# Slot-0 padding writes of a routed expert layer: one DMA-issuing queue or two

## The diff under test

The padding of slot 0 is written for experts 0 to 7 by SP and for experts 8 to 15 by ScalarE, on its own queue. ScalarE waits for `pad_ready`, issues its eight writes, and only then preloads the Gelu table. Slot 1's padding stays with SP. Both queues count on the same semaphore, and SP waits for all sixteen as before.

```diff
@@ SP
-            def pads(s):
-                for e0 in range(0, E, 4):
+            def pads(s, experts):
+                for e0 in experts:
                     sp.load(ends, base_i[0:1, s, e0:e0 + 4])
...
-            pads(0)
+            pads(0, range(0, E // 2, 4))
             sp.wait_ge(table_ready, 1)
...
-            pads(1)
+            pads(1, range(0, E, 4))
...
@@ ScalarE
             exponent_of_logits(A)
+            ends = [act.alloc_register(f"end{i}") for i in range(4)]
+            act.wait_ge(pad_ready, 1)
+            for e0 in range(E // 2, E, 4):
+                act.load(ends, base_i[0:1, 0, e0:e0 + 4])
+                for i, r in enumerate(ends):
+                    e = e0 + i
+                    start = act.snap(r, min_val=e * REGION, max_val=e * REGION + N)
+                    act.dma_start(routed[0][bass.ds(start, P), :], pad_row[:]).then_inc(pad_in[0], 16)
             act.preload_act_table(ACT.Gelu)
             act.wait_ge(table_ready, 1)
```

## The computation

```python
# x: (8, 1024, 128) float32
x = _layernorm(x + attn(x, ...))                # softmax attention, one head
logits = x_flat @ Wr + br                       # 16 experts
topk_w, topk_idx = top_k(softmax(logits), 2)
topk_w = topk_w / sum(topk_w)
h = einsum('nc,ech->neh', x_flat, W1) + b1      # each token, its two experts
h = gelu(_layernorm(h, g1, be1))
expert_out = einsum('neh,eho->neo', h, W2) + b2
x = _layernorm(x + sum(expert_out[topk_idx] * topk_w))
```

## Baseline

| what | value |
|---|---|
| time, median of 3 executions | 624.89 us (623.83 to 627.11) |
| the profiled execution's own time | 623.79 us |
| its span in the profile | 622.0 us |
| PE busy (TensorE matmul) | 502.7 us, 81% |
| DVE busy (VectorE) | 450.5 us, 72% |
| ACT busy (ScalarE) | 362.1 us, 58% |
| POOL busy (GpSimd) | 336.7 us, 54% |
| padding writes of slots 0 and 1 into `routed_rows` | 32, 66.0 KB each, all on SP's queue, 1.8 us median to landing |

### Profiler output for the unedited kernel

How to read it: one execution, slowest core, us unless ns; L and a number is a source line. 1 busy time by engine, 2 the same in 40 slices (tenths; PEclk the granted TensorE clock), 3 DMA queues, 4 the chain that set the end, 5 groups by cost and what they waited for, 6 DMA issues and landing times.

```text
span 622.0 us, 12383 instructions
## 1 busy us (share of the span) xinstructions
PE 502.7 (81%) x2976; PEld 393.1 (63%) x2976; DVE 450.5 (72%) x2249; ACT 362.1 (58%) x868; POOL 336.7 (54%) x369
## 2 busy tenths in 40 slices
PE   4889999999999999999985148889899268888730
PEld 3677777787776877778763036777777156666520
DVE  2667788988888888888988616767776087878780
ACT  2456666766567665666654245766666067777740
POOL 0010215745556554665666740777777526667775
PEclk9999999999999999999997559988898678998655
DMA  6300001000011000110051354555332045545310
GB/s 178 117 1 3 0 1 36 32 23 27 28 35 36 23 23 28 36 35 28 27 166 41 112 132 102 156 144 133 103 101 65 21 113 149 139 138 146 96 45 1
DMA packets 54677, 43.84 MB, mean 70 GB/s; under 512 B 10825, under 2 KB 48409, under 8 KB 54608
## 3 DMA queue, kind: packets, MB, share of 16 engines
q1 hardware_dynamic: 45392, 25.98, 15.8%
q0 software_dynamic: 9216, 17.07, 8.2%
HBM read 22.73 MB, written 22.35 MB: 72 GB/s over the span
## 4 chain that ended last, share of the span: by engine, by line
PE 43%; DVE 15%; issue 13%; POOL 12%; SPq 6%; ACT 5%; DMA 3%; ACTq 1%; POOLq 0%; DVEq 0%
PE value_sum L565 8%; POOL partial_rows L454 8%; PE turned L545 8%; PE scores L467 4%; PE scores L469 4%; PE scores L468 4%; POOL out_dram L454 4%; PE work L574 2%; SPq L355 2%; DVE raw_max L960 2%; SPq L348 2%; PE value_sum L467 2%; PE value_sum L469 1%; PE value_sum L468 1%; DVE stats L986 1%
## 5 line engine op out<-in xcount | busy, mean ns | idle before, releaser
L421 POOL DMA_INDIRECT routed_rows<-x,place x128 | 124.4, 972 | 61.2 <-issue 34.7
L454 POOL DMA_INDIRECT out_dram<-row_out,row_in x80 | 78.7, 983 | 46.7 <-ACT row_out L870 23.4
L454 POOL DMA_INDIRECT partial_rows<-row_out,row_in x80 | 78.7, 983 | 46.2 <-issue 23.2
L752 ACT ACTIVATE probs<-scores,minus_max 128x1024 f32<-128x1024 f32 x64 | 71.6, 1119 | 32.4 <-DVE minus_max L962 32.0
L960 DVE TENSOR_REDUCE raw_max<-scores 128x1 f32<-128x1024 f32 x64 | 78.1, 1220 | 17.0 <-PE scores L469 16.7
L763 ACT COPY pT<-turned 128x512 f32<-128x512 f32 x64 | 37.5, 586 | 78.1 <-PE turned L545 77.6
L1271 DVE BATCH_NORM_STATS2 row_stats<-scores 128x6 f32<-128x128 f32 x160 | 44.9, 293 | 49.8 <-PE scores L690 49.8
L850 ACT ACTIVATE normed<-scores,row_rstd 128x128 f32<-128x128 f32 x160 | 45.7, 369 | 59.6 <-DVE row_rstd L1260 58.0
L860 ACT ACTIVATE actT<-turned,g_cols 128x128 f32<-128x128 f32 x160 | 60.5, 466 | 18.9 <-PE turned L704 18.9
L545 PE MATMUL turned<-ident,probs 128*128 128x128 f32 x512 | 66.6, 273 | 2.8 <-ACT probs L752 2.7
L545 PEld LDWEIGHTS turned<-ident,probs 128*128 128x128 f32 x512 | 59.2, 141 | 12.7 <-ACT probs L752 5.6
(11 more groups left out here) (225 smaller groups left out, 1177.8 us busy)
## 6 DMA issues: line engine op xcount, KB each, us to landing
row_in<-routed_rows SPq DMA_DIRECT2D x160, 66.0 KB
partial_in<-partial_rows SPq DMA_DIRECT2D x80, 64.0 KB
x_tok<-in_L_attn_x_dram SPq DMA_DIRECT2D x8, 512.0 KB, 4.2
routed_rows<-pad_row SPq DMA_DIRECT2D x32, 66.0 KB, 1.8
routed_rows<-x,place POOLq DMA_INDIRECT x128, 2.3
partial_rows<-row_out,row_in POOLq DMA_INDIRECT x80
out_dram<-row_out,row_in POOLq DMA_INDIRECT x80
partial_rows<-pad_row SPq DMA_DIRECT2D x16, 64.0 KB
```

The lines of the kernel that those rows point to most:

```text
L421: pool.indirect_dma_start(routed[s], bass.IndirectOffsetOnAxis(ap=place[rows_buffer(C)][:, t, s:s + 1], axis=0), x1[rows_buffer(C)][:, t, ...
L454: pool.indirect_dma_start(target, bass.IndirectOffsetOnAxis(ap=index, axis=0), row_out[g % OUT_BUFFERS][:, t, :], None, bounds_check=size ...
L752: act.activation(probs[s % 2][:], scores[s % 2][:].rearrange("p a b -> p (a b)"), ACT.Exp, bias=minus_max[:, s % 2:s % 2 + 1], accum_out=t ...
```

## On the chip

About level: a run takes 0.47% less time than it did.

The changed kernel takes 622.42 us (median of 20 executions, 619.79 to 625.15), the kernel before, timed with it, 625.2 us (20 executions, 622.45 to 628.92). The ratio is 0.9953, with a 95% interval of 0.9936 to 0.9969: 0.47% faster, which is 2.9 us by the ratio and 2.8 us by the medians.

The account below looks back on a forecast made before the run. The prediction took one queue, SP's issuing of the padding writes between attention and the expert phase, as the bound. It summed 624.9 - 4.6 = 620.3 us, took 620.7 us, and gave a range of 618.7 to 624.3 us.

Parts of the forecast that it names:

- The bound was one queue, not the DMA engines: Between attention and the expert phase, SP's queue alone was taken as the bound, issuing sixteen padding writes for 9.71 us.
- Sixteen writes on two queues take half as long: Slot 0's padding: eight writes on each queue, SP issuing for 4.9 us instead of 9.71 us, ScalarE at the same pace.
- The last write lands about 2 us after its issue, so that the tile table becomes the last condition, and the gain is 4.6 us: Before the first row loads: padding in near 354.2, table read at about 354.6 instead of 359.18, a gain of 4.6 us.
- its last lands near 354.2: Landing of SP's last padding write of slot 0, after issuing ends at about 352.6 us.
- The last slot-0 scatter lands in about 2.4 us, ahead of the tile table: GpSimd's last slot-0 scatter, started at 351.15, lands by about 353.6 to 354.5; the tile table is complete at 354.32.
- The gain reaches the end, less a few tenths: From first row load through PE and GpSimd, the head's 4.6 us reaches the end, less tenths if ScalarE issues more slowly.
- ScalarE's Gelu table load, put behind the writes, costs nothing: On ScalarE after its padding writes, the table load ends near 354, well before its first work on loaded rows.
- the way to the other side: Rival at the padding writes: shared descriptor work saves nothing, ScalarE's issues stretch, head loses about 1 us, time about 626; no separate chance.
- Faster by over 0.5%: Outcome class for the whole kernel's time, given chance 0.73, beside 0.23 within 0.5% and 0.04 slower by over 0.5%.

## Afterwards

### Why the prediction was right in its range, and which steps missed

**The main cause.** Before, SP issued sixteen padding writes one after another for 9.71 us, and everything of the expert phase waited for the last to land. Split over two queues they are issued in 4.72 us. The head, the time from the start of the cast that makes the end addresses (the mark) to the first row load, fell from 12.91 to 10.18 us (10.34 in a second trace), and the kernel from 625.2 to 622.42 us, ratio 0.9953 [0.9936, 0.9969]. The last write then took 4.27 us to land instead of 1.97 us, which is where the rest of the issuing saved was lost. That the head's gain goes through to the end is borne out by a run that removed the late writes altogether: its head was 4.35 us shorter than before and its time 4.8 us (3.1 to 6.4).

**The bound was one queue, not the DMA engines: right for the kernel before.** The 16 engines were 44% to 56% busy, in windows of 2 us, while SP issued.

**Sixteen writes on two queues take half as long: right.** 4.65 and 4.72 us; the prediction said 4.9.

**The last write lands about 2 us after its issue, so that the tile table becomes the last condition, and the gain is 4.6 us: this step missed.** The term "its last lands near 354.2", which took the landing time of one queue, 1.97 us in the kernel before, for that of two, was mis-sized: it measured 4.27 and 4.45 us. Of about 5.0 us saved in issuing (9.71 - 4.72), 2.3 us went back into the landing, which leaves the 2.7 us seen. The padding stayed the last condition, about 2 us behind the tile table (357.95 against 355.92 us).

**The last slot-0 scatter lands in about 2.4 us, ahead of the tile table: this missed as well.** It took 4.4 us in the changed kernel and landed at 357.15 us, 1.2 us behind the table. Had the padding alone come earlier, this scatter would have been the last condition.

The landing grew while the 16 DMA engines were nearly full. A write is 128 rows of 528 bytes, 67.6 thousand bytes (66.0 KB in the profile's count). One queue offers 16 x 67.6 KB in 9.71 us, or 111 GB/s, and GpSimd's scatters 67.6 KB every 1.27 us, or 53 GB/s: 164 GB/s together, and windows of 2 us of the kernel before show 135 to 169. Two queues offer 229 + 53 = 282 GB/s, and the most that such a window shows is 244. What was tried against this reading: with all sixteen writes on ScalarE's queue alone the last landed in 2.01 us, so it is not that queue; with the slot-1 scatters held back it was 3.76 us, so they are a part; with half the rows per write, and a slower pace, it was 2.52 us; with four writes on each queue the first landed in 1.9 and 2.4 us and the last in 3.2 and 4.0 us, so the delay builds up in the burst.

The traces also split the landing in two: from the last issue to the end of the last padding packet, and from there to the completion that SP sees. With one queue the two parts are 1.2 and 0.7 us (before) and 1.4 and 0.6 us (ScalarE alone). In the changed kernel they are 2.6 and 1.7 us, in its second trace 3.4 and 1.0 us, with the slot-1 scatters held back 2.5 and 1.3 us, with four writes on each queue 2.0 and 2.0 us, and with half the rows 1.5 and 1.0 us. The first part grows with the burst, as a backlog in the engines does. The second grew too, and nothing here shows why. Nor do the rates give the whole size of the first: (282 - 244) x 4.72 us is 0.18 MB, or 0.7 us of backlog, an estimate, against 1.4 to 2.2 us measured. The packets also took longer each: the sixteen writes took 38.5% of the engines' time over 12 us, against 30.4% before. So the late landing is shown to go with nearly full DMA engines, and to shrink when the load is taken away; how its 2.3 us divide among the causes is open.

The Trainium skill, in "DMA: Bandwidth & Descriptors", section "Issuing engines are not separate DMA queues", says that transfers started by different engines share the same 16 DMA engines, and that starting them from several saves only the sequencer's time to issue. Both halves show in this case: 5.0 us of issue time were saved, and no bandwidth was won beyond what the engines had free. The same section calls that issue time usually small beside the transfer. Here it is not: a write took 0.61 us of queue time, 0.33 us of it the issue itself and the rest the making of its address, for 67.6 KB, which the DMA engines move in 0.28 us at 244 GB/s.

**The gain reaches the end, less a few tenths: right, by the medians.** The head gained 2.6 to 2.7 us and the kernel 2.8 to 2.9 us. One run does not fit: with all sixteen writes on ScalarE's queue the head was 1.1 us longer than before, and the time 1.0 us shorter by the medians (ratio 0.9981 [0.9959, 1.0003]). From GpSimd's first delivery to the end of the span the eight traces give 232.6 to 233.9 us, with heads that differ by 6 us. From the first row load to that delivery they give 28.7 to 31.0 us. The two profiled spans stand the wrong way round (after is 1.4 us longer) because the mark came 1.6 us later, the stretch from row load to delivery took 1.4 us more and the rest 1.1 us more, against the 2.7 us gained in the head. TensorE's granted clock (the number after POOL's busy time) fell back to half in the first trace of the changed kernel, as these windows show, before and then after:

```profile
374.00:378.00 4.00, 2.63 (x18) 2.00 (x16) 3.40 (x27) 1.09 (x5) 0.00 (x0) 0.84 0.49 116
378.00:382.00 4.00, 3.35 (x24) 2.58 (x24) 2.46 (x21) 3.55 (x11) 0.00 (x0) 1.00 0.46 106
```

```profile
374.00:378.00 4.00, 2.05 (x16) 1.75 (x15) 3.61 (x29) 1.62 (x5) 0.00 (x0) 0.85 0.42 102
378.00:382.00 4.00, 4.00 (x20) 3.47 (x19) 1.08 (x10) 3.02 (x9) 0.00 (x0) 0.50 0.47 109
```

At 0.50 (1.2 GHz) eight products of `L690` took 2.01 us, at 1.00 (2.4 GHz) 1.16 us. This second fall was full in the first trace of the change and in the run with ScalarE alone, where the stretch took 31.0 us in both; it was partial in the second trace of the change (0.75 and 0.83, 28.7 us), and absent before and with the late padding removed (29.6 us in both). It was also absent with four writes on each queue, where the stretch took 30.3 us, so it does not by itself explain how long the stretch takes. The same kernel has it in full and in part, with 31.0 and 28.7 us, so it is not read as a cost of the change.

**ScalarE's Gelu table load, put behind the writes, costs nothing: right.** It ended at 355.35 us, and ScalarE's next work came at 363.95 us, when the first rows were in.

**The range and the way to the other side.** 622.42 us lies inside 618.7 to 624.3, 1.7 us above the 620.7 named as likeliest. "Faster by over 0.5%" had 0.73, and the measured ratio, a gain of 0.47%, lies just short of that line, with an interval on both sides of it. The rival, that shared descriptor work would stretch the issues and leave sixteen writes as long as before, did not occur: an issue on SP took 0.33 us, as before, and one on ScalarE 0.36 us.

### What to carry to other kernels

Where a row of small DMAs with register-made addresses stands ahead of a stage, compare its pace (time per issue) with what the DMA engines need for each; if the queue is the slower, a second queue helps, but only up to the rate of the engines. In this kernel the landing time then grew from 2.0 to 4.3 us, and that of GpSimd's scatters with it. Don't carry the landing time of a single stream over to two; look in the DMA view at how full the engines already are: at half busy, doubling the pace filled them here. When a gain is smaller than the spread between executions, measure from a common mark inside the trace, and leave the end to the medians.

### What the runs showed of the hardware that was not expected

- A DMA of 64 rows took longer to issue than one of 128: 0.48 us (473 to 679 ns) on SP and 0.49 us on ScalarE, against 0.33 and 0.36 us. Its cause was not looked for.
- A single queue of 67.6 KB writes landed them in a median of 1.8 us (SP) or 2.0 us (ScalarE) and, with a stream of scatters, kept the 16 DMA engines half busy. Two queues filled them at up to 244 GB/s; the last write landed after 4.3 to 4.5 us in bursts of eight each and after 4.0 us already in bursts of four each, and the scatters' median landing went from 2.3 to 3.4 us.
- After two-queue bursts the completion came 1.0 to 2.0 us behind the last padding packet, where with one queue it came 0.6 to 0.7 us behind.
